# A shared period of two attentions: when VectorE searches, masks and takes maxima, and when TensorE issues the first scores

**Trace summary.** The page is one execution under the profiler, slowest core; times in us unless marked ns, Lnnn a source line. Parts: engine busy times, 40 slices in busy tenths (PEclk is TensorE's granted clock), DMA queues, the critical chain, the costliest instruction groups (busy, mean ns, idle before and its releaser), DMA issues.

```text
span 2288.5 us, 35171 instructions
## 1 busy us (share of the span) xinstructions
PE 1622.9 (71%) x9608; PEld 1081.9 (47%) x9608; DVE 1480.8 (65%) x3595; ACT 1468.5 (64%) x3671; POOL 325.0 (14%) x1057
## 2 busy tenths in 40 slices
PE   3656566677788887887788878766888888125970
PEld 2333334445555554554555545544555555124860
DVE  3879988878878887787788777877322322131324
ACT  5878888778888887777887877785434454001320
POOL 1121212111111111111111111120000000123014
PEclk8777777789889999899999989987889999557995
DMA  3000000000000000001000000000000000702223
GB/s 94 15 9 13 20 13 11 8 27 17 27 16 18 15 17 29 17 16 36 15 17 16 22 24 15 13 18 8 14 16 15 24 21 1 262 28 92 92 86 99
DMA packets 59806, 75.26 MB, mean 33 GB/s; under 512 B 5776, under 2 KB 52368, under 8 KB 59280
## 3 DMA queue, kind: packets, MB, share of 16 engines
q1 hardware_dynamic: 56464, 63.99, 8.8%
q0 software_dynamic: 3072, 8.39, 1.1%
HBM read 51.91 MB, written 20.45 MB: 32 GB/s over the span
## 4 chain that ended last, share of the span: by engine, by line
PE 37%; issue 26%; DVE 22%; ACT 6%; POOL 4%; DVEq 2%; DMA 1%; SPq 1%; POOLq 0%; ACTq 0%
PE sc L545 6%; PE os_ps L559 5%; PE pt L551 4%; PE bank_b L690 4%; DVE next L1000 4%; PE ox_ps L559 3%; DVE below L989 3%; DVE neg_max L1047 3%; DVE ps_sb L1038 2%; PE sc L777 2%; PE bank_a L536 1%; PE bank_a L535 1%; POOL y_pick L518 1%; POOL x_pages L512 1%; DVE below L997 1%
## 5 line engine op out<-in xcount | busy, mean ns | idle before, releaser
L805 ACT ACTIVATE side_unused<-s_sb,neg_cut 128x512 bf16<-128x512 f32 x512 | 366.3, 736 | 0.0
L828 ACT ACTIVATE px_sb<-sc,neg_max 128x512 f32<-128x512 f32 x256 | 174.8, 694 | 189.2 <-DVE neg_max L1047 189.2
L1047 DVE TENSOR_REDUCE neg_max<-sc 128x1 f32<-128x512 f32 x256 | 164.3, 684 | 191.7 <-PE sc L545 191.4
L1038 DVE SCALAR_TENSOR_TENSOR ps_sb<-s_sb,found,ps_sb 128x512 f32<-128x512 f32 x256 | 181.5, 745 | 120.9 <-issue 86.4
L797 ACT ACTIVATE s_sb<-sc 128x512 f32<-128x512 f32 x256 | 151.2, 602 | 137.9 <-PE sc L545 137.8
L551 PE MATMUL pt<-ident,ps_sb 128*128 128x128 f32 x1024 | 151.7, 291 | 98.6 <-ACT px_T L840 51.1
L559 PE MATMUL os_ps<-ps_T,vs_sb 128*64 128x256 f32 x1024 | 176.5, 504 | 38.0 <-DVE rows_ok L1019 38.0
L809 ACT ACTIVATE side<-s_sb,neg_cut 128x512 bf16<-128x512 f32 x256 | 183.8, 726 | 21.9 <-POOL neg_cut L434 21.9
L551 PEld LDWEIGHTS pt<-ident,ps_sb 128*128 128x128 f32 x1024 | 116.3, 147 | 158.5 <-issue 91.7
L551 PE MATMUL pt<-ident,px_sb 128*128 128x128 f32 x1024 | 164.3, 308 | 29.9 <-ACT px_sb L828 28.5
L840 ACT COPY px_T<-pt 128x512 f32<-128x512 f32 x256 | 139.6, 601 | 62.9 <-PE pt L551 61.3
(11 more groups left out here) (212 smaller groups left out, 3443.7 us busy)
## 6 DMA issues: line engine op xcount, KB each, us to landing
ws_pair<-w_self SPq DMA_DIRECT2D x96, 128.0 KB, 2.0
wx_pair<-w_cross SPq DMA_DIRECT2D x96, 128.0 KB, 2.0
x_pages<-blank SPq DMA_DIRECT2D x2, 2944.0 KB, 22.2
x_page<-x_pages SPq DMA_DIRECT2D x23, 256.0 KB, 2.8
y_rows<-y_page SPq DMA_DIRECT2D x23, 256.0 KB, 2.1
w_gu<-w_gate_up SPq DMA_DIRECT2D x8, 512.0 KB, 7.5
x_T<-xT SPq DMA_DIRECT2D x4, 512.0 KB, 4.0
x_res<-x SPq DMA_DIRECT2D x4, 512.0 KB, 4.0
```

Source lines behind the costliest of these rows:

```text
L805: ins = nc.scalar.activation(side_unused[:, i, :], s_sb[:, j, i, :], ACT.Sign, bias=neg_cut[:, j, c, i:i + 1], scale=1.0, accum_out=sides[ ...
L828: nc.scalar.activation(px_sb[:, k, :], sc[h][:], ACT.Exp, bias=neg_max[:, k:k + 1], scale=1.0, accum_out=sumx[:, pair % 2, at:at + 1]).the ...
L1038: nc.vector.scalar_tensor_tensor(out=ps_sb[:, i, :], in0=s_sb[:, g % RING, i, :], scalar=found[:, g % RING, 1, i:i + 1], in1=ps_sb[:, i, : ...
L1047: nc.vector.tensor_reduce(neg_max[:, k:k + 1], sc[h][:], AX.X, ALU.max, negate=True).then_inc(max_ready, 1)
```

**Timings so far.**

| what | value |
|---|---|
| median of three runs | 2293.85 us (2293.16 to 2298.8) |
| the profiled execution | 2290.28 us, its span 2288.5 us |
| busy, share of the span | TensorE matmuls 71%, VectorE 65%, ScalarE 64%, GpSimd 14% |
| 100 to 500 us (self-attention alone): TensorE, VectorE, ScalarE busy | 247.68, 343.42, 323.72 us of 400 |
| 900 to 1100 us (both): the same | 161.62, 154.45, 157.86 us of 200 |
| 1600 to 1800 us (cross-attention alone): the same | 170.25, 64.59, 80.05 us of 200 |
| 600 to 1500 us: VectorE idle until cross-attention's scores / before a mask | 42.8 us, 29 times / 39.1 us (issue) and 19.6 us (ScalarE's exponentials) |
| 600 to 1500 us: ScalarE idle until self scores / until maxima | 82.8 us, 33 times / 75.8 us, 33 times |

**Task.**

```python
# x: (4, 512, 256), ctx: (4, 512, 192)
# self-attention, 16 heads of 64
dots = einsum('bhid,bhjd->bhij', q, k) * 256 ** -0.5
thresh = top_k(dots, 51)[0][..., -1:]             # 51st largest of each row of 512
dots = where(dots >= thresh, dots, -max)
out = einsum('bhij,bhjd->bhid', softmax(dots), relu(v))
x = layernorm(x + out @ W_out.T + b_out)
# cross-attention, 16 heads of 64
sim = einsum('bhid,bhjd->bhij', x @ w_q, ctx @ w_k) * 64 ** -0.5
x = layernorm(x + softmax(sim) @ (ctx @ w_v) @ w_o + b_o)
# mixture of 8 experts, the two best for each row
x = layernorm(x + moe(x))
```

**Patch.** On VectorE, `next_below(low, 0)` moves from behind the first masks, tops and maxima to the head of the period, ahead of `read_ok`; the first `maxima` moves from behind the masks and tops to just ahead of `check`. Later in the period, `rest_of_k` of self-attention and the second `maxima` move ahead of `pick`. On TensorE, the matmul into `ok_ps` moves behind the first self scores and the turning of cross-attention's tiles, and the first cross scores move up to just behind it, ahead of `weigh_values` and the spreading of the inverses. ScalarE's and GpSimd's lists stay as they were, and no operation is added or removed.

```diff
--- before.py
+++ after.py
@@ -620,13 +620,14 @@
             for p in range(-1, LAST + GROUPS):
                 c = p - SHIFT
                 old, weigh = self_group(p, 3), self_group(p, 4)
+                self_scores(p, 0)
+                turn_cross(p, 2 * c - 1)
                 if old is not None:
 
                     pe.wait_ge(ok_ready, old + 1)
                     after(pe, os_ready, (old - 1) // 2)
                     nc.tensor.matmul(ok_ps, ones_col[:], row_ok[:], start=True, stop=True).then_inc(ok_summed, 1)
-                self_scores(p, 0)
-                turn_cross(p, 2 * c - 1)
+                cross_scores(p, 0)
                 if weigh is not None:
                     for h in range(2):
                         pe.wait_ge(turned_s[h], 2 * (weigh + 1))
@@ -650,7 +651,6 @@
                     after(pe, vs_copied, pairs_before(p))
                     pe.wait_ge(qkx_ready, 2 * crossed_before(p))
                     spread_inverse(bank_a, invx[:, n % 2]).then_inc(invx_spread, 1)
-                cross_scores(p, 0)
                 turn_self(p, 0)
                 m, k = self_pair(p), cross_pair(p)
                 if m is not None:
@@ -1099,8 +1099,12 @@
 
                     dve.wait_ge(px_ready, TP * (n + 1))
                     nc.vector.reciprocal(invx[:, n % 2, :], sumx[:, n % 2, :]).then_inc(invx_ready, 1)
+                if low is not None:
+                    next_below(low, 0)
                 if old is not None:
                     read_ok(old)
+                if crossing is not None:
+                    maxima(2 * crossing)
                 if old is not None:
                     check(old)
                     mask(old, 0)
@@ -1108,10 +1112,6 @@
                 if new is not None:
                     top(new, 0)
                     top(new, 1)
-                if crossing is not None:
-                    maxima(2 * crossing)
-                if low is not None:
-                    next_below(low, 0)
                 n = spread_self(p)
                 if n is not None:
 
@@ -1132,19 +1132,20 @@
                     rest_of_q(bank_a, qs_low, qs_high, qks_ready, qs_high_ready, m + 1)
                 if low is not None:
                     next_below(low, 2)
+                if m is not None:
+                    rest_of_k(bank_b, ks_low, ks_high, SCALE["self"], qks_ready, ks_high_ready, m + 1)
+                if crossing is not None:
+                    maxima(2 * crossing + 1)
+                if low is not None:
                     pick(low)
                 if tile is not None and tile[2] == NT - 1:
                     normalise_rows(tile, outs_before(p))
-                if crossing is not None:
-                    maxima(2 * crossing + 1)
                 n = spread_cross(p)
                 if n is not None:
 
                     dve.wait_ge(pvx_done, 2 * (n + 1))
                     dve.wait_ge(invx_copied, n + 1)
                     nc.vector.tensor_tensor(ox_T[:, n % OUT_RING, :], ox_ps[:], invx_wide[:], ALU.mult).then_inc(ox_ready, 1)
-                if m is not None:
-                    rest_of_k(bank_b, ks_low, ks_high, SCALE["self"], qks_ready, ks_high_ready, m + 1)
                 if new is not None:
                     top(new, 2)
                     top(new, 3)
```

**Forecast.** No engine is full in shared periods; the loop through VectorE, TensorE and ScalarE bounds them. About 2.5 plus 2.4 us for 21 pairs, some 100 us, less some 10 us slack: about 2385 us, range 2300 to 2440.

**Effect.** Change in run time: +8.7%.

The kernel takes 2494.56 us, the median of four runs, against 2295.73 us before (four runs as well): a ratio of 1.0866 (95% interval 1.0840 to 1.0892), 199 us more. The profiled execution has a span of 2497.0 us, against 2288.5 us.

What follows compares the result with a forecast made beforehand.

Steps and rivals of the forecast that it cites:

- late read: Odd shared periods: weigh_values, both spreadings and ScalarE's inverse copy wait for read_ok, some 5 us later; about 2.5 us per pair.
- late masks: Even shared periods: masks behind search and maxima move the first turning about 3.4 us later; 1 us given back, 2.4 us remain.
- Early cross scores: Odd shared periods: TensorE's cross scores come early enough for VectorE's search at the period's head; no cost counted.
- VectorE's idle time filled: Head of odd shared periods: VectorE searches two tiles, 4.93 us, instead of idling 1.36 us before mask and 2.45 us before maxima.
- Cross-attention alone gains a little: Periods with cross-attention alone: the change makes them a little faster; no size given.

**Why the prediction was wrong in size, though not in direction.**

The prediction said slower, likeliest 2385 us and at most 2440 us. Measured were 2494.56 us against 2295.73 us, a ratio of 1.0866 (1.0840 to 1.0892).

The main cause is VectorE's first search of the period, some 5 us, which now stands ahead of short work that TensorE waits for: the read of the check (`read_ok`), and behind it the check and the first two masks. With these put ahead of the search again, and all else of the change left in place, the kernel took 2326.95 us: about 170 of the 199 us came back. The table undoes the change step by step. The steps are differences of the ratios, times 2296 us; a shared period is counted from ScalarE's first copy of self-attention's scores to the same copy of the next period, in the profiled execution, as the mean of 19 even and of 19 odd periods.

| kernel | ratio (95% interval) | step | even, us | odd, us |
|---|---|---|---|---|
| before | 1 | | 26.2 | 27.6 |
| the change | 1.0866 (1.0840 to 1.0892) | | 30.6 | 31.4 |
| VectorE's read of the check ahead of the search again | 1.0638 (1.0596 to 1.0679) | -52 us | 32.3 | 28.9 |
| check and first masks ahead of the search as well | 1.0124 (1.0077 to 1.0171) | -118 us | 28.0 | 28.6 |
| TensorE's first cross scores behind the spreading again | 0.9928 (0.9891 to 0.9965) | -45 us | 26.6 | 27.0 |

The step that failed is the sum of what the late read and the late masks cost. The prediction had 2.5 us for the read in an odd shared period, 2.4 us for the masks in an even one, and little or nothing in self-attention alone. Measured, an odd shared period grew by 3.8 us, an even one by 4.4 us, and self-attention alone by 44.0 us. Two things were missing:

- The read holds `weigh_values`, TensorE's weighing of self-attention's values, in nearly every period and not in odd shared ones alone. TensorE waited for it 61 times in 64, 187.0 us in all, against 19 times and 38.0 us before. Of these waits 20, with 87.7 us, lie ahead of the 10th copy of the inverse, where there had been none.
- TensorE works more slowly after such a wait. The 1024 matmuls of `weigh_values` took 617 ns each in the mean, against 504 ns before; in one odd shared period of each kernel the 16 of them took 3.68 us at a granted clock of 0.50 (1.2 GHz), against 2.87 us at 0.65, a mean of stretches at 1.2 and 2.4 GHz.

The 52 and the 118 us are no prices of the read and of the masks by themselves. The masks follow the check, which needs the read, so no run can have them early and the read late; and while the read is late, TensorE's wait for it hides most of its wait for the masks. So the division holds for this order of undoing only.

- **Late read: right in mechanism, too narrow in place.** The prediction held `weigh_values`, the spreading and ScalarE's list behind the read: 52 us in 21 odd shared periods. A run with the read early, and a wait for the search put ahead of `weigh_values` alone, confirms the path: 1.0945 (1.0914 to 1.0977), against 1.0638 without that wait. That putting the read back gave 52 us too is chance: in the profiled executions 28.8 us came back in self-attention alone and 15.2 us in the shared stretch, where odd periods became 2.5 us shorter but even ones 1.7 us longer.
- **Late masks: a term that was too small.** The prediction moved the first turning of self-attention about 3.4 us later in each even period and gave 1 us back. With the read early, late masks made an even period 4.3 us longer (32.3 against 28.0 us). The turning came 2.1 us later in the mean, and cross-attention's weighing, two steps behind it, 4.1 us later, as TensorE stood idle ahead of the turning and then often worked at half the clock. In one such period it idled for 3.20 us, its granted clock fell from 1.00 to 0.50 (2.4 to 1.2 GHz), and the projection behind the turning took 5.63 us, against 3.23 us at 1.00 in a period with early masks. The Trainium skill's page "TensorE: Matmul & The Clock Gate" says, under "HAM oscillation — how this bites in real kernels", that in a matmul kernel which waits for DMA between its bursts the wait throttles the clock again, so that the next burst starts slow; the trace agrees for a wait for VectorE, with 0.50 behind the wait. The prediction had no term for that. The projection ran at a granted clock under 0.6 in 13 of 22 even periods with the read early and the masks late, but in 2 of 22 in the changed kernel, where the idle time and the slow clock fall on `weigh_values` instead.
- **Early cross scores: right for the change as a whole, a cost once the rest is undone.** The prediction said that cross scores come early enough, and took their new place as free. In the changed kernel they wait in front of a `weigh_values` that waits for the read anyway, and with VectorE's new order TensorE's pays: VectorE's alone made the kernel 1.1972 times as long (1.1944 to 1.2000), with TensorE's it is 1.0866 times. With VectorE's old order TensorE's new one cost 3.3% (1.0278 to 1.0378), and with read and masks early the place of these scores alone cost 45 us: they need a bank that ScalarE is still copying out, TensorE works in order, and so in one odd period `weigh_values` started 3.02 us behind the read's end instead of 0.15 us.
- **VectorE's idle time filled: right for the first maxima, and small.** In odd shared periods VectorE no longer waited for scores ahead of them (2.45 us before in one such period, none after). But its waits for scores ahead of all maxima came to 199.3 us after the change, against 191.4 us before, as those ahead of the second maxima of even shared periods grew from 18.5 to 73.9 us. With the three costs undone, the rest of the change is worth 0.7%, about 16 us. The earlier `rest_of_k` and second maxima are part of that and weren't tried by themselves.
- **Cross-attention alone gains a little: not shown.** From the last spreading of self-attention to the end it took 654.7 us instead of 658.8 us in one execution each; executions of one kernel differ by more than that (2490.76 to 2498.8 us).

How the 170 us are shared between TensorE's idle time, its slower clock and the later output tile, for which VectorE waited 176.0 us after the change and 85.9 us before, wasn't measured.

**What to carry to other kernels.**

When work is pulled ahead into an engine's idle time, list what now stands behind it, and follow each wait on the other engines, in every kind of period: here 5 us of search, whose result is needed only a period later, went in front of three short operations (a read, two masks) that TensorE waits for, and ScalarE behind TensorE. Put short producers first, and the long work that has slack behind them. Where two late producers feed the same engine, undoing one shows only what the other doesn't hide. An instruction that stands early in an engine's list costs nothing only if it is ready by then, or if what stands behind it waits longer anyway; and the two halves of a reordering can't be judged apart, as TensorE's new order alone cost 3.3%, VectorE's 19.7%, and both together 8.7%.

**What was not expected of the hardware.**

The price of a wait on TensorE is more than its length. The 16 matmuls of weigh_values took 1.95 us with the clock at 1.00 (an even period of the run with the read put ahead of the search again), 2.87 us before the change with a granted clock of 0.65 in that stretch, and 3.68 us after it with 0.50. From 600 to 1500 us the mean granted clock was 0.92 before, 0.87 after the change, and 0.94 in the kernel with the three costs undone.

Behind the read VectorE's program loads a register and branches on it, and the profile shows idle time as "issue" ahead of the first mask there: 1.28 to 2.41 us in three periods, but none where the read stood 5 us earlier (with the read alone put ahead, the mask followed right behind the maxima). How much of it is the register and the branch wasn't measured. That it is not what the late read cost is shown by the run that had the read early and only weigh_values late: it took 2516.17 us.
